# Single-head layer: item banks from two to four, K and Q items moved to steps 3 to 5, output halves to steps 6 and 7

**Profiler page.** One profiled execution on the slowest core, in us unless ns is written; L12 is line 12 of the kernel. 1 busy time (PEld: TensorE's weight loads), 2 busy tenths in 40 slices (PEclk: granted clock), 3 DMA queues, 4 the chain that ended last, 5 costly groups with the idle time before them and its releaser, 6 DMA issues. The chain is left out here.

```text
span 2890.1 us, 69049 instructions
## 1 busy us (share of the span) xinstructions
PE 2571.9 (89%) x25218; PEld 1347.3 (47%) x25218; DVE 1989.6 (69%) x2310; ACT 1630.0 (56%) x2890; POOL 1726.3 (60%) x1148
## 2 busy tenths in 40 slices
PE   3699999999999999999999899999889988996989
PEld 1244444444444444444444444444334444442986
DVE  5787877878787787877878778787155555553344
ACT  1366666666666666666666666666535555544202
POOL 3377777777777777777777677777733233322230
PEclk8799999999999999999999999999999999998999
DMA  4011111010111101111011111101013333334432
GB/s 167 23 24 24 32 28 34 24 24 23 24 42 28 24 23 24 28 27 39 23 24 24 24 38 26 30 24 38 1 30 70 62 65 65 63 62 86 110 89 116
DMA packets 211832, 125.31 MB, mean 43 GB/s; under 512 B 149696, under 2 KB 182464, under 8 KB 211136
## 3 DMA queue, kind: packets, MB, share of 16 engines
q1 hardware_dynamic: 211520, 120.94, 17.7%
HBM read 28.33 MB, written 8.39 MB: 13 GB/s over the span
## 5 line engine op out<-in xcount | busy, mean ns | idle before, releaser
L437 POOL TENSOR_TENSOR pair_sum<-probs 128x1024 f32<-128x1024 f32 x512 | 1212.4, 2368 | 556.3 <-ACT probs L511 556.3
L511 ACT ACTIVATE probs<-ring_ps 128x512 f32<-128x512 f32 x2048 | 1112.1, 600 | 604.1 <-PE ring_ps L704 599.7
L849 DVE TENSOR_REDUCE part_max<-quad_ps 128x4 f32<-128x2048 f32 x512 | 1169.6, 2284 | 229.3 <-PE quad_ps L694 224.5
L704 PE MATMUL ring_ps<-q_stack,k_stack 97*128 97x256 f16 x4096 | 643.7, 278 | 7.7 <-ACT probs L511 5.9
L716 PE MATMUL avs_ps<-probs,v_keys 128*32 128x256 f32 x8224 | 561.5, 391 | 2.2 <-POOL pair_sum L437 2.2
L704 PEld LDWEIGHTS ring_ps<-q_stack,k_stack 97*128 97x128 f16 x4096 | 306.6, 98 | 390.8 <-issue 222.3
L1191 POOL TENSOR_TENSOR prob_part<-prob,prob_part 128x1024 f16<-128x1024 f32 x64 | 136.2, 2127 | 361.9 <-ACT prob_part L1245 361.9
L694 PE MATMUL quad_ps<-k_high,q_high 32*128 32x512 f16 x2048 | 209.3, 399 | 132.9 <-DVE part_max L849 91.9
L721 PE MATMUL avs_ps<-pair_sum,ones 128*32 128x256 f32 x4112 | 320.5, 384 | 0.0
L716 PEld LDWEIGHTS avs_ps<-probs,v_keys 128*32 128x32 f32 x8224 | 216.8, 110 | 205.6 <-issue 103.8
L1329 PE MATMUL s_ps<-ks,qs 128*128 128x512 f16 x768 | 184.5, 392 | 22.3 <-DVE qs L1384 22.2
(11 more groups left out here) (244 smaller groups left out, 3457.2 us busy)
## 6 DMA issues: line engine op xcount, KB each, us to landing
q_stack<-q_high SPq DMA_DIRECT2D x256, 64.0 KB, 2.0
k_stack<-k_high SPq DMA_DIRECT2D x256, 64.0 KB, 2.0
style<-style_in SPq DMA_DIRECT2D x16, 1024.0 KB, 10.0
X<-x_in SPq DMA_DIRECT2D x8, 1024.0 KB, 15.5
q_stack<-q_low SPq DMA_DIRECT2D x128, 64.0 KB, 2.0
k_stack<-k_low SPq DMA_DIRECT2D x128, 64.0 KB, 2.0
out<-X SPq DMA_DIRECT2D x8, 1024.0 KB, 4.0
probs<-w_in SPq DMA_DIRECT2D x2, 1024.0 KB, 8.6
```

The source lines that it names most:

```text
L437: nc.gpsimd.tensor_tensor(pair_sum[step % 2][:], probs_of[:, :, 0:QUARTER], probs_of[:, :, QUARTER:2 * QUARTER], ALU.add).then_inc(add_don ...
L511: nc.scalar.activation(probs[step % 4][:, g, :], bank_of(s, step, g, is_last(u)), ACT.Exp, scale=HEAD_SCALE).then_inc(act_free, 1)
L704: last = nc.tensor.matmul(out[:, kb * QUARTER:(kb + 1) * QUARTER], k_stack[s][0:MAX_ROW + 1, g, j * P:(j + 1) * P], q_stack[s][0:MAX_ROW + ...
L849: nc.vector.reduce_max(part_max[:, :, i, half], quad_ps[:], AX.X).then_inc(quad_free, 1)
```

**Timings so far.**

| quantity | before |
|---|---|
| timed runs | 2888.04 us median (2885.78 to 2889.75) |
| profiled execution | 2891.79 us, span 2890.1 us, clock 0.964 |
| single-head layer in the span | about 2102 to 2662 us |
| PE, DVE, ACT, POOL busy, whole span | 89%, 69%, 56%, 60% |
| window 2323 to 2383 us (60.00 us), busy | PE 53.87, DVE 32.02, ACT 31.01, POOL 19.11 us |
| ScalarE exponential, scaling, of 128x1024 | 1114 ns, 1149 ns |
| GpSimd remainder, of 128x1024 | 2127 ns |
| VectorE addition to X, of 128x512 | 692 ns |

**Task.**

```python
h = _group_norm(x, gn_w, gn_b)
hf = h.reshape(B, C, H * W)                       # 256 channels, 1024 positions
q = jnp.einsum('oc,bcn->bno', qw, hf) + qb
k = jnp.einsum('oc,bcn->bno', kw, hf) + kb
v = jnp.einsum('oc,bcn->bno', vw, hf) + vb
w_ = jax.nn.softmax(jnp.einsum('bnc,bmc->bnm', q, k) * C ** (-0.5), axis=-1)
o = jnp.einsum('bnm,bmc->bnc', w_, v)
o = jnp.einsum('oc,bnc->bon', ow, o) + ob[None, :, None]
return x + o.reshape(B, C, H, W)
```

**Patch.**

`item_ps` gets four banks, and an item's bank is its running number modulo four, over the boundary between batches as well. The credit on `item_free` goes from 2 to 4. K and Q of the next batch stand in steps 3, 4 and 5, with the group sums behind them; the first output half moves from steps 5 and 6 to steps 6 and 7. No item is added or dropped.

```diff
     ((("v", 0), ("v", 1)), (("v", 2), ("v", 3))),
     ((("out_before", 0),), ()),
     ((("out_before", 1),), ()),
-    ((("k", 0), ("k", 1)), (("k", 2), ("k", 3))),
-    ((("q", 0), ("q", 1)), ()),
-    ((("out", 0),), (("gn", 0), ("gn", 1))),
+    ((("k", 0), ("k", 1)), (("k", 2),)),
+    ((("k", 3), ("q", 0)), (("q", 1),)),
+    ((("q", 2),), (("q", 3), ("gn", 0), ("gn", 1))),
+    ((("out", 0),), ()),
     ((("out", 1),), ()),
-    ((("q", 2), ("q", 3)), ()),
 )
...
+ITEM_BANKS = 4
...
-        item_ps = ctx.enter_context(nc.psum_tensor("item_ps", [P, 2, HALF], F32))
+        item_ps = ctx.enter_context(nc.psum_tensor("item_ps", [P, ITEM_BANKS, HALF], F32))
...
+        def item_bank_of(n, e, item):
+
+            return (FIRST_ITEMS + e * ITEMS + item_place(n, item)) % ITEM_BANKS
...
                         if what == "out":
-                            pe.wait_ge(item_free, item_count(n, ("v", 3)) + 2)
-                    emit_item(n, e if what in ("v", "out") else 1 - e, item, item_place(n, item) % 2,
+                            pe.wait_ge(item_free, item_count(n, ("v", 3)) + ITEM_BANKS)
+                    emit_item(n, e if what in ("v", "out") else 1 - e, item, item_bank_of(n, e, item),
                               item_count(n, item))
...
                 if i == 0:
 
-                    pe.wait_ge(item_free, n * ITEMS + (FIRST_ITEMS + 2))
+                    pe.wait_ge(item_free, n * ITEMS + (FIRST_ITEMS + ITEM_BANKS))
...
                     if i == 5 and not is_last_batch(n):
-                        dve.wait_ge(item_free, item_count(n, ("gn", CB - 1)) + 2)
+                        dve.wait_ge(item_free, item_count(n, ("gn", CB - 1)) + ITEM_BANKS)
                         chain = chain_of(n + 2)
```

More of the change, by code:

```diff
@@ L1040 @@
 FIRST_ITEMS = CB + 4 * CB
-assert ITEMS % 2 == 0 and LAST_ITEMS % 2 == 0 and FIRST_ITEMS % 2 == 0
+ITEM_BANKS = 4
+assert 2 * ITEMS % ITEM_BANKS == 0
 def is_last_batch(n):
@@ L1218, in step_items @@
                     if item[0] in "vkq":
-                        high_part(n, e if item[0] == "v" else 1 - e, item, item_place(n, item) % 2,
+                        high_part(n, e if item[0] == "v" else 1 - e, item, item_bank_of(n, e, item),
                                   item_count(n, item), split_count(n, item))
@@ L1224, in _ @@
             for x, item in enumerate([("k", j) for j in range(4)] + [("q", j) for j in range(4)]):
-                high_part(0, 0, item, x % 2, CB + x + 1, x + 1)
+                high_part(0, 0, item, (CB + x) % ITEM_BANKS, CB + x + 1, x + 1)
             act.wait_ge(zero_made, 4)
@@ L1303, in step_items @@
                     if what == "gn":
-                        emit_item(n + 2, e, item, item_place(n, item) % 2, item_count(n, item))
+                        emit_item(n + 2, e, item, item_bank_of(n, e, item), item_count(n, item))
                         continue
@@ L1349, in _ @@
             for x, item in enumerate([("k", j) for j in range(4)] + [("q", j) for j in range(4)]):
-                emit_item(0, 0, item, x % 2, CB + x + 1)
+                emit_item(0, 0, item, (CB + x) % ITEM_BANKS, CB + x + 1)
             pe.wait_ge(wov_split, 2)
@@ L1367, in _ @@
             for m in range(CB):
-                emit_item(B, 1, ("out_before", m), m, END + (m + 1))
+                emit_item(B, 1, ("out_before", m), (END + m) % ITEM_BANKS, END + (m + 1))
         @block.vector
@@ L1396, in step_items @@
                     what, j = item
-                    bank, count = item_place(n, item) % 2, item_count(n, item)
+                    bank, count = item_bank_of(n, e, item), item_count(n, item)
                     if what == "gn":
@@ L1416, in apply_norm @@
                 last.then_inc(h_made, 1)
-            nc.vector.memset(credit[:, 0:2], 0.0).then_inc(item_free, 2)
-            dve.wait_ge(item_free, 2)
+            nc.vector.memset(credit[:, 0:2], 0.0).then_inc(item_free, ITEM_BANKS)
+            dve.wait_ge(item_free, ITEM_BANKS)
             nc.vector.memset(credit[:, 7:8], 0.0).then_inc(gn["made"], 1)
@@ L1439, in _ @@
             for x, item in enumerate([("k", j) for j in range(4)] + [("q", j) for j in range(4)]):
-                low_part(0, item, x % 2, x + 1)
-            dve.wait_ge(item_free, CB + 2)
+                low_part(0, item, (CB + x) % ITEM_BANKS, x + 1)
+            dve.wait_ge(item_free, CB + ITEM_BANKS)
             for _ in chain_of(1):
@@ L1491, in _ @@
             for m in range(CB):
-                add_output(B - 1, 1, m, m, END + (m + 1))
-            dve.wait_ge(item_free, END + (CB + 2))
+                add_output(B - 1, 1, m, (END + m) % ITEM_BANKS, END + (m + 1))
+            dve.wait_ge(item_free, END + (CB + ITEM_BANKS))
 FEAT_GROUPS = 8
```

**Outcome.** Run time went down by 0.5%.

The changed kernel took 2873.35 us (median, 2872.0 to 2880.76), beside 2889.75 us for the kernel before (2885.78 to 2891.22). The ratio is 0.995 with a 95% interval of 0.9936 to 0.9963: 16.4 us between the medians, 0.5 to 0.6% faster.

A forecast was written before the change was run, and what follows sets the result against it. TensorE was taken as the bound, 53.87 of 60 us busy in mid-batch. Seven batches come out even (6.8 against 6.7 us), the last saves about 6 us, the clock adds 3: about 3 us off, 2885 us, range 2872 to 2899.

The forecast's parts named there:

- The waits that go away: TensorE's waits on VectorE freeing item banks: 3.0 us at first scores, 1.5 V, 1.5 K, 0.7 group sums; 6.7 per batch.
- The wait for the channel statistics: TensorE at the group sums: waits 4.7 us per batch, as the subtraction of q1 stands before the statistics on VectorE.
- the other new waits: Per batch on TensorE: about 1.0 us at the first output item for q2's bank, 0.2 us for transposes at step 1.
- come out even: First seven batches: new waits of 6.8 us per batch against 6.7 us removed, so no change within some 7 us.
- The clock: TensorE's clock falls after a wait, 3 us lost after a 3 us wait; 3 us added to the forecast in all.
- strongest way to 2899 us: The clock falls behind the statistics wait in every batch, 7 x 2 us more, giving 2899 us.
- The last batch: Earlier step 7 chain and partly filled 10.9 us wait save about 4.7 us, V 1.2 us more; about 6 us off.

**Why the prediction was right in its direction and too small in its size.**

The forecast was 2885 us, 3 us off the kernel before (2888.04 us then), with a range of 2872 to 2899; the kernel took 2873.35 us beside 2889.75 us, 16.4 us off. The size was short by 13 us. That the time still lies in the range, 1.4 us from its fast edge, is in part luck, and the direction was hardly more than a guess: the chances were 0.38 for faster by over 0.2%, 0.35 for within 0.2% and 0.27 for slower, and 2885 us itself lies within 0.2%.

**The main cause.** Two more banks take away the waits of V, K and group-sum items for a bank: 12.0, 11.0 and 4.9 us in total before, none after. With the four banks and the old order of items the kernel took 2862.8 us, 24.1 us under the kernel before on the same chip. The new order of the items then costs: with only two banks it took 2950.71 us. With four banks it turns the 3.0 us wait at a batch's first scores into 0.9 us, but adds a wait of 4.3 us for the channel statistics and a slow clock behind it, so a middle batch took 64.8 us in place of 62.3. Only the last batch is better for it, by 7.7 us (72.2 against 79.8 us). The cost hangs on one place: with four banks, the new order and the statistics moved ahead of the VectorE subtraction of the second Q item (q1), the kernel took 2856.74 us, less than the 2862.8 us with the old order.

**The waits that go away** were put at 3.0 us at the first scores, 1.5 at V, 1.5 at K and 0.7 at the group sums, 6.7 us per batch. This held: the seven batches waited 46.74 us at these places before (V's 1.5 us is a mean, 3.4 us in the first batch and 0.9 to 1.3 us in the others), V, K and group sums no longer wait for a bank, and the first scores wait 0.9 us for the addition of the output item, as forecast.

**The wait for the channel statistics** was forecast at 4.7 us, because on VectorE they now stand behind the subtraction of q1, which waits for ScalarE's scaling, cast and copy. It measured 4.3 us, seven times (4.2 us in the last of them). That q1 is what holds them was shown by moving the statistics ahead of it: this wait fell to 0.67 us in six of seven batches, 2.44 us in the other, and a middle batch from 64.70 to 61.23 us.

**The step that failed: the other new waits.** The prediction added 1.0 us at the first output item, for the bank of the third Q item (q2), and 0.2 us for the DMA transposes at step 1. Neither occurred. The prediction's replay of the timeline had run the scores of step 6, which follow the group sums, at full speed; they ran at half clock for a part, 4.44 us instead of 2.75, and the bank came free meanwhile. With 18 filler matmuls, whose result is overwritten, put into the wait for the statistics, the clock stayed up, and there the output item did wait 0.70 us. The clock's loss and the bank's wait lie over each other, and the sum had counted both. The new waits are 4.3 + 0.8 = 5.1 us per batch, not 6.8, so the waits of the seven batches fell from 46.74 to 35.97 us, by 10.8 us, where "come out even" was forecast. This is the largest part of the miss.

**The clock** was given 3 us more in all. The seven batches got 7.8 us shorter (462.4 to 454.7 us) with 10.8 us less of waits; that leaves 3.0 us, a remainder and not a measurement of the clock. The slow rows themselves give about as much: before, three batches had slow first scores (5.30, 4.45 and 5.30 us in place of 2.76) and the V items of the first batch ran at a clock of 0.61 over 4.2 us, some 8 us together; after, the scores behind the 4.3 us wait were slow in all seven, by 1.7 us or more, some 12 us. So the term is of the right size, an estimate from these rows. The prediction's loss of 3 us for one fall was 2.5 us in the batch it was read from (5.30 against 2.76 us). Its strongest way to 2899 us, a fall behind the statistics in every batch, came true in its condition and not in its time: the old falls at the first scores went away, and the slow scores hid the bank's wait.

**The last batch** was put at 4.7 us of transposes and 1.2 us at V, about 6 us. It won 8.8 us (80.9 to 72.2). Its waits for transposes, and for the exponential, fell from 5.45 + 10.86 + 0.16 to 1.70 + 8.77 + 0.15 + 0.99 us, or by 4.9 us. From its first to its second scores it took 7.84 us in place of 11.04: 3.2 us, of which the sum had only V's 1.2. The other 2.0 us are mainly the slow clock behind the old wait at the first scores (4.45 us in place of 2.76). That term was left out. Behind the transposes the clock took different shares too: 0.70 over 7.3 us and 0.88 over 12.0 us before, 1.00 over 5.2 us and 0.80 over 13.2 us after, which is most of the 0.7 us left.

**The first batch's preparation** got 1.0 us shorter (16.0 to 15.0 us from the first group sums to the first scores), also left out. The banks did it: the two kernels with two banks took 16.0 and 16.2 us there, those with four 14.9 to 15.0. Together: 10.8 - 3.0 + 8.8 + 1.0 = 17.6 us, which is what the two traces differ by in the layer; as 3.0 is the remainder of the seven batches, the sum is bound to come out and proves nothing of its own.

**What to carry to other kernels.**

More buffers and a new order are two changes: time each alone, since here the buffers brought 24 us and the order took back a part of it, until one instruction group was moved. When work is moved between steps, look at what stands in the in-order queue of the consumer behind the moved item; an item that waits 3 us for another engine holds everything that follows it, and moving the statistics ahead of it was worth 3.5 us of a 64.7 us batch. In a replay of a timeline, a wait and the slow clock behind it can hide a later wait, so they are not to be added without laying them over each other.

**What the runs showed of the hardware.**

Work that is thrown away kept TensorE's clock up. Behind an idle time of 4.32 us the granted clock was 0.63 over 4.2 us, between the levels of 1.2 and 2.4 GHz; with 4.05 us of filler matmuls in that idle time it was 1.00, and the kernel with 18 more matmuls per batch was 0.9 us faster in a middle batch (63.80 against 64.70 us). The Trainium skill, page "TensorE: Matmul & The Clock Gate", section "Part 1: The HAM clock gate", states that the throttled level is the default and that activity releases it; the filler run agrees. In the changed kernel, waits of 0.79 to 0.86 us at the first scores brought no fall in any batch (scores of 2.76 us), and those of 4.2 to 4.3 us at the group sums did in seven of seven. Waits of 2.8 to 3.0 us at the first scores did so in four of seven batches of the kernel before and in six of seven with four banks and the old order. Two of the kernel before:

```profile
2251.10 2.76 PE L1329 MATMUL s_ps<-ks,qs 128*128 128x512 f16 x12 [2.96 <-DVE qs L1384]
2315.65 5.30 PE L1329 MATMUL s_ps<-ks,qs 128*128 128x512 f16 x12 [2.96 <-DVE qs L1384]
```

The product behind the statistics, a VectorE instruction of 128x8, took 0.17 us when it started just ahead of GpSimd's remainder of 128x1024 (2406.74 and 2406.77 us) and 2.08 us when it started 0.07 us behind one of 2.12 us, and both then ended together. That happened once in the eight of that trace; no run here tests why.
